# Scaling the softmax probabilities on GpSimd ahead of their transposes, in a conditioned transformer block

### Which function is being tuned?

```python
def reference(x, cond, W_mod, b_mod, W_qkv, W_out, b_out, W1, b1, W2, b2):
    # x (4, 512, 256), cond (4, 256); 16 heads of 64; hidden width 1024; all f32
    mod = silu(cond[:, None, :]) @ W_mod + b_mod
    sh_msa, sc_msa, g_msa, sh_mlp, sc_mlp, g_mlp = split(mod, 6, axis=-1)
    x = x + g_msa * attention(layernorm(x) * (1 + sc_msa) + sh_msa)
    x = x + g_mlp * feed_forward(layernorm(x) * (1 + sc_mlp) + sh_mlp)
    return x

def attention(x):
    q, k, v = split(x @ W_qkv, 3, axis=-1)          # each to (4, 512, 16, 64)
    attn = softmax(einsum('bqhd,bkhd->bhqk', q, k) * 64 ** -0.5, axis=-1)
    return einsum('bhqk,bkhd->bqhd', attn, v).reshape(4, 512, 1024) @ W_out + b_out

def feed_forward(x):
    return gelu(x @ W1 + b1, approximate=False) @ W2 + b2
```

### What does the change do?

GpSimd multiplies each slot's 128x1024 probabilities in place by the reciprocals of their sums, and TensorE's transposes wait for that multiply. VectorE takes the reciprocals in every slot, at its end, where it waits for the slot's exponentials. The spread of reciprocals, its four transposes on TensorE, ScalarE's copy of them and the product on VectorE are gone. The high part of the head output is now a ScalarE copy straight from PSUM at the head of slot 2, and the low part a VectorE subtraction that waits for it ahead of the slot's maximum. GpSimd's preparation of the later weights is cut in quarters, one after each slot's multiply.

```diff
-        recip = sb("recip", [P, QT, 2], F32)
-        one = sb("one", [P, 1], F32)
+        recip = sb("recip", [P, 2, 2], F32)
...
+        o_hi_of = r1[:, 0:NP * T].rearrange("p (n t) -> p n t", n=NP)
+        o_lo_of = r1[:, NP * T:2 * NP * T].rearrange("p (n t) -> p n t", n=NP)
...
-        recip_rep = sb("recip_rep", [P, QT, 2, DH], F32)
-        o_norm = sb("o_norm", [P, 2, T], F32)
...
         def _(pool):
             nc.gpsimd.memset(ident[:, :], 0.0).then_inc(wrest_step, 1)
             nc.gpsimd.memset(ones[:, :], 1.0)
-            nc.gpsimd.memset(one[:, :], 1.0)
             nc.gpsimd.memset(w_scale[:, :], WS)
             nc.gpsimd.memset(bias_rows[:, :, :], 0.0)
             pool.wait_ge(wrest_step, 1)
             nc.gpsimd.affine_select(out=ident[:, :], in_=ident[:, :], compare_op=ALU.not_equal, fill=1.0, base=0,
                                     pattern=[[-1, P]], channel_multiplier=1).then_inc(consts_ready, 1)
-            def wrest_part(i):
+            def wrest_part(i, quarter):
                 raw, hi, lo = ((wout_raw, wout_hi, wout_lo), (w1_raw, w1_hi, w1_lo), (w2_raw, w2_hi, w2_lo))[i]
-
+                n = PAIRS * D // 4
+                part = slice(n * quarter, n * (quarter + 1))
+                hi, lo = (w[:, :, :].rearrange("p c n -> p (c n)")[:, part] for w in (hi, lo))
                 pool.wait_ge(wrest_hi_ready, i + 1)
-                nc.gpsimd.tensor_tensor(raw, raw, w_scale[:, :].to_broadcast([P, PAIRS * D]), ALU.mult).then_inc(wrest_step, 1)
-                pool.wait_ge(wrest_step, i + 2)
-                nc.gpsimd.tensor_tensor(lo[:, :, :].rearrange("p c n -> p (c n)"), raw, hi[:, :, :].rearrange("p c n -> p (c n)"),
-                                        ALU.subtract).then_inc(wrest_ready, 1)
+                nc.gpsimd.tensor_tensor(raw[:, part], raw[:, part], w_scale[:, :].to_broadcast([P, n]), ALU.mult).then_inc(wrest_step, 1)
+                pool.wait_ge(wrest_step, 4 * i + quarter + 2)
+                nc.gpsimd.tensor_tensor(lo, raw[:, part], hi, ALU.subtract).then_inc(wrest_ready, 1)
             def pair(j, u):
-                if exists(j, back=1):
-
-
-                    pool.wait_ge(recip_ready, j)
-                    if exists(j, back=2):
-                        pool.wait_ge(recip_turned, j - 1)
-                    nc.gpsimd.tensor_tensor(recip_rep[:, :, :, :].rearrange("p t h d -> p (t h) d"),
-                                            recip[:, :, :].rearrange("p t h -> p (t h)").unsqueeze(2).to_broadcast([P, 2 * QT, DH]),
-                                            one[:, :].unsqueeze(2).to_broadcast([P, 2 * QT, DH]),
-                                            ALU.mult).then_inc(recip_rep_ready, 1)
-                if exists(j, back=2):
-
-                    n = j - 2
-                    b, h = (n // PAIRS, n % PAIRS)
-                    pool.wait_ge(o_norm_ready, j - 1)
-                    nc.gpsimd.tensor_copy(o_hi[:, b, h, :], o_norm[:, u, :]).then_inc(o_hi_ready, 1)
-                    pool.wait_ge(o_hi_ready, j - 1)
-                    nc.gpsimd.tensor_tensor(o_lo[:, b, h, :], o_norm[:, u, :], o_hi[:, b, h, :], ALU.subtract).then_inc(o_lo_ready, 1)
-                if isinstance(j, int) and 1 <= j < FIRST:
-                    wrest_part(j - 1)
+                for qt in range(QT):
+                    s = QT * j + qt
+                    if exists(j):
+
+                        pool.wait_ge(recip_ready, s + 1)
+                        nc.gpsimd.tensor_tensor(probs[:, qt % 2, :, :], probs[:, qt % 2, :, :],
+                                                recip[:, qt % 2, :].unsqueeze(2).to_broadcast([P, 2, T]),
+                                                ALU.mult).then_inc(probs_scaled, 1)
+                    if isinstance(j, int) and 1 <= j < FIRST:
+                        wrest_part(j - 1, qt)
             over_pairs(pool, pair)
...
                 for qt in range(QT):
                     s = QT * j + qt
                     back = 1 if qt < 2 else 0
+                    if qt == 2 and exists(j, back=2):
+
+                        act.wait_ge(vals_made, KC * (j - 1))
+                        nc.scalar.activation(o_hi_of[:, j - 2, :], ps_vals[:, :], ACT.Copy).then_inc(o_hi_ready, 1)
                     if exists(j, back=back):
-                        if qt == 2 and exists(j, back=2):
-
-                            act.wait_ge(vals_made, KC * (j - 1))
                         turn_part(s - 2, u if qt >= 2 else 1 - u, (qt + 2) % QT)
                     if qt == 0 and exists(j, ahead=1):
                         k_part(j + 1)
...
                         nc.scalar.activation(v_hi[:, 2 * u:2 * u + 2, :, :],
                                              ps_proj[:, :].rearrange("p (k w m) -> p k w m", k=2, w=2), ACT.Copy,
                                              scale=1 / WS).then_inc(v_hi_ready, 1)
-                    if qt == 2 and exists(j, back=1):
-                        act.wait_ge(recip_turned, j)
-
-                        nc.scalar.activation(o_norm[:, 1 - u, :], ps_proj[:, :], ACT.Copy).then_inc(recip_T_ready, 1)
                     if exists(j):
                         act.wait_ge(max_ready, s + 1)
                         for h in range(2):
...
                     s = QT * j + qt
                     if qt == 2 and exists(j, back=2):
-                        dve.wait_ge(vals_made, KC * (j - 1))
-                        dve.wait_ge(recip_T_ready, j - 1)
-                        nc.vector.tensor_tensor(o_norm[:, u, :], ps_vals[:, :], o_norm[:, u, :], ALU.mult).then_inc(o_norm_ready, 1)
+                        dve.wait_ge(o_hi_ready, j - 1)
+                        nc.vector.tensor_tensor(o_lo_of[:, j - 2, :], ps_vals[:, :], o_hi_of[:, j - 2, :],
+                                                ALU.subtract).then_inc(o_lo_ready, 1)
                     if exists(j):
                         dve.wait_ge(scores_made, s + 1)
                         nc.vector.tensor_reduce(neg_max[:, qt % 2, :], ps_scores[qt % 2][:, :, :], AX.X, ALU.max,
...
                                                     ps_turn[:, h, :].rearrange("p (k q) -> p k q", k=KC),
                                                     probsT_hi[:, tu, h, :, tq * P:(tq + 1) * P],
                                                     ALU.subtract).then_inc(turn_lo_ready, 1)
-                    if qt == 0 and exists(j, back=1):
-
-                        dve.wait_ge(probs_ready, QT * j)
-                        if exists(j, back=2):
-                            dve.wait_ge(recip_rep_ready, j - 1)
-                        nc.vector.reciprocal(recip[:, :, :], sums[:, 1 - u, :, :]).then_inc(recip_ready, 1)
                     if qt == 0 and exists(j, ahead=1):
                         k_part(j + 1)
                     if qt == 1 and exists(j, ahead=1):
...
                         dve.wait_ge(v_hi_ready, j + 1)
                         lo_of(v_lo[:, 2 * u:2 * u + 2, :, :], ps_proj[:, :].rearrange("p (k w m) -> p k w m", k=2, w=2), 1 / WS,
                               v_hi[:, 2 * u:2 * u + 2, :, :], v_lo_ready)
+                    if exists(j):
+
+                        dve.wait_ge(probs_ready, s + 1)
+                        if qt >= 2 or exists(j, back=1):
+                            dve.wait_ge(probs_scaled, s - 1)
+                        nc.vector.reciprocal(recip[:, qt % 2, :], sums[:, u, qt, :]).then_inc(recip_ready, 1)
                     if isinstance(j, int) and j == NP and qt == QT - 1:
                         dve.wait_ge(xr_loaded, 16)
                         start[0] = count[0]
...
                         ins.then_inc(scores_made, 1)
                     if exists(j, back=1 if qt < 2 else 0):
-                        pe.wait_ge(probs_ready, s - 1)
+                        pe.wait_ge(probs_scaled, s - 1)
                         for h in range(2):
                             if qt != 2 or exists(j, back=1):
                                 pe.wait_ge(turn_lo_ready, 2 * (s - 3) + h + 1)
...
                     if qt == 2 and exists(j, back=1):
-                        pe.wait_ge(recip_rep_ready, j)
-                        pe.wait_ge(q_lo_ready, j + 2 if exists(j, ahead=1) else NP)
                         if not exists(j):
                             pe.wait_ge(v_lo_ready, NP)
-                        for t in range(QT):
-                            ins = nc.tensor.transpose(ps_proj[:, t * P:(t + 1) * P],
-                                                      recip_rep[:, t, :, :].rearrange("p h d -> p (h d)"), ident[:, :])
-                        ins.then_inc(recip_turned, 1)
-
-
                         pe.wait_ge(turn_lo_ready, 2 * QT * j)
                         pe.wait_ge(v_lo_ready, j)
                         if isinstance(j, int) and j == 1:
                             pe.wait_ge(xnT_lo_ready, DC * B)
                         if exists(j, back=2):
-                            pe.wait_ge(o_norm_ready, j - 1)
```

(12 more changed lines are left out.)

### Where does the old version spend its time?

How to read it: one execution, slowest core, us unless ns; L and a number is a source line. 1 busy time by engine, 2 the same in 40 slices (tenths; PEclk the granted TensorE clock), 3 DMA queues, 4 the chain that set the end, 5 groups by cost and what they waited for, 6 DMA issues and landing times.

```text
span 681.1 us, 13556 instructions
## 1 busy us (share of the span) xinstructions
PE 639.7 (94%) x4322; PEld 399.6 (59%) x4322; DVE 513.0 (75%) x853; ACT 455.4 (67%) x1007; POOL 114.9 (17%) x112
## 2 busy tenths in 40 slices
PE   5868876999999999999999999999999999999996
PEld 4544443555555556565555556556555776777755
DVE  6878899788887888888878888887888555555552
ACT  3469764778887878788777878877788416343360
POOL 0002635111211112122111211211122210000000
PEclk9989887999999999999999999999999999999999
DMA  8672110122221112322111122211111400000000
GB/s 271 216 209 48 47 31 16 48 56 67 55 52 46 46 46 50 71 55 55 46 46 46 46 68 58 58 46 46 46 47 46 126 1 1 32 1 31 0 32 32
DMA packets 42438, 39.92 MB, mean 59 GB/s; under 512 B 7080, under 2 KB 40880, under 8 KB 42416
## 3 DMA queue, kind: packets, MB, share of 16 engines
q1 hardware_dynamic: 42416, 39.62, 22.1%
HBM read 12.34 MB, written 2.10 MB: 21 GB/s over the span
## 4 chain that ended last, share of the span: by engine, by line
PE 84%; DVE 4%; SPq 4%; ACT 4%; issue 2%; DMA 2%; ACTq 0%; DVEq 0%
PE ps_scores L911 16%; PE ps_turn L921 15%; PE ps_vals L868 14%; PE ps_proj L800 8%; PE ps_proj L802 7%; PE ps_proj L801 7%; PE ps_scores L802 4%; PE ps_scores L801 4%; PE ps_scores L800 4%; DVE wqkv L609 2%; PE ps_proj L953 2%; SPq L301 1%; DMA r<-in_L_cond_W_mod_dram 1%; PE ps_vals L802 1%; PE ps_vals L800 1%
## 5 line engine op out<-in xcount | busy, mean ns | idle before, releaser
L676 DVE TENSOR_REDUCE neg_max<-ps_scores 128x2 f32<-128x1024 f32 x128 | 156.1, 1219 | 31.6 <-PE ps_scores L911 31.6
L493 ACT ACTIVATE r<-ps_scores,neg_max 128x512 f32<-128x512 f32 x256 | 173.7, 691 | 1.0 <-DVE neg_max L676 1.0
L685 DVE TENSOR_TENSOR r<-ps_turn,r 128x512 f16<-128x512 f32 x256 | 164.1, 682 | 8.4 <-ACT r L437 8.3
L437 ACT ACTIVATE r<-ps_turn 128x512 f16<-128x512 f32 x256 | 139.6, 600 | 36.8 <-PE ps_turn L921 32.9
L911 PE MATMUL ps_scores<-r 128*128 128x512 f16 x512 | 134.0, 385 | 11.4 <-DVE wqkv L609 5.7
L921 PE MATMUL ps_turn<-ident,r 128*128 128x128 f32 x1024 | 136.0, 276 | 8.8 <-DVE r L685 8.8
L921 PEld LDWEIGHTS ps_turn<-ident,r 128*128 128x128 f32 x1024 | 121.5, 143 | 36.1 <-issue 11.8
L911 PEld LDWEIGHTS ps_scores<-r 128*128 128x128 f16 x512 | 42.6, 98 | 81.7 <-issue 46.6
L868 PE MATMUL ps_vals<-r,v_hi 128*64 128x512 f16 x512 | 80.1, 393 | 2.4 <-DVE xnT_lo L615 1.8
L373 POOL TENSOR_TENSOR recip_rep<-recip,one 128x512 f32<-128x512 f32 x32 | 33.2, 1038 | 274.0 <-DVE recip L694 274.0
L626 DVE SCALAR_TENSOR_TENSOR r<-ps_proj,r 128x512 f16<-128x512 f32 x63 | 43.5, 690 | 15.3 <-ACT r L431 10.2
(11 more groups left out here) (123 smaller groups left out, 956.5 us busy)
## 6 DMA issues: line engine op xcount, KB each, us to landing
r<-r SPq DMA_DIRECT2D x128, 128.0 KB, 2.4
r<-r SPq DMA_DIRECT2D x128, 64.0 KB, 2.0
r<-in_L_cond_W_qkv_dram SPq DMA_DIRECT2D x2, 1152.0 KB, 7.2
r<-in_x_dram SPq DMA_DIRECT2D x4, 512.0 KB, 6.7
r<-in_L_cond_W_dram SPq DMA_DIRECT2D x2, 1024.0 KB, 14.2
wqkv<-in_x_dram SPq DMA_DIRECT2D x1, 2048.0 KB, 8.2
out_dram<-wqkv SPq DMA_DIRECT2D x8, 256.0 KB, 2.2
r<-in_L_cond_W_mod_dram SPq DMA_DIRECT2D x1, 1024.0 KB, 6.6
```

Of the source, the lines that this page charges most:

```text
L437: nc.scalar.activation(probsT_hi[:, u, h, :, qt * P:(qt + 1) * P], ps_turn[:, h, :].rearrange("p (k q) -> p k q", k=KC), ACT.Copy).then_in ...
L493: e = nc.scalar.activation(probs[:, qt % 2, h, :], ps_scores[qt % 2][:, h, :], ACT.Exp, bias=neg_max[:, qt % 2, h:h + 1], accum_out=sums[: ...
L676: nc.vector.tensor_reduce(neg_max[:, qt % 2, :], ps_scores[qt % 2][:, :, :], AX.X, ALU.max, negate=True).then_inc(max_ready, 1)
L685: nc.vector.tensor_tensor(probsT_lo[:, tu, h, :, tq * P:(tq + 1) * P], ps_turn[:, h, :].rearrange("p (k q) -> p k q", k=KC), probsT_hi[:, ...
```

### How long did it take before?

| | |
|---|---|
| time, median of 3 | 683.47 us (681.33 to 688.78) |
| span of the profiled execution | 681.1 us |
| TensorE busy | 639.7 us (94%) |
| VectorE busy | 513.0 us (75%) |
| ScalarE busy | 455.4 us (67%) |
| GpSimd busy | 114.9 us (17%) |
| the chain that ended last, TensorE's share | 84% |
| ScalarE copy of a 128x512 transposed tile (L437) | 600 ns, 256 times |
| VectorE reciprocal of a pair's sums, 128x8 (L694) | 192 ns |
| GpSimd's spread of reciprocals in two pairs that follow each other starts at | 299.99 and 314.91 us, a pair in 14.92 us |
| scores of slots 1, 2, 3, 0 and 1 in that stretch start at | 299.82, 303.73, 306.78, 310.71 and 314.82 us |
| last exponentials of slots 1, 2 and 3 end at | 304.99, 308.14 and 312.91 us |
| first weight load of their transposes, two slots on, at | 307.44, 311.36 and 315.48 us |

### Faster or slower?

Slower: a run takes 3.8% more time than it did.

The changed kernel takes 709.23 us (708.22 to 710.13), the kernel before beside it 682.59 us. The ratio is 1.038, with a 95% interval of 1.034 to 1.043: slower. The profiled execution has a span of 707.4 us against 681.1.

A forecast was written before the change was run, and what follows sets the result against it. TensorE was taken to bound the attention, busy 149.75 of 150 us. 683.5 us before, plus 13 for steady pairs, plus 5 for first pairs, minus 1 at the end, gave about 701 us, range 684 to 718.

The forecast's parts named there:

- TensorE as the bound: In the attention TensorE is the bound, busy 149.75 of 150 us at full clock.
- The value of the removed transposes: Four transposes of reciprocals leave TensorE, 0.60 us a pair; 32 pairs would give about 17 us back.
- The order on VectorE: Slot 2's maximum and the transposed tile's low parts come late; slot 3's transposes wait, 0.65 to 1.0 us a pair.
- The loop through the reciprocals: Other slots: maximum waits for previous exponentials and their reciprocal, closing a loop of 15.1 to 15.9 us a pair against 14.92.
- GpSimd just fits: GpSimd's multiply takes about 1.9 us a slot; reciprocal and multiply need about 2.2 of 2.5 to 3.2 us available.
- The first pairs: GpSimd waits for a weight's high part ahead of the next slot's multiply, and TensorE with it: about 5 us.
- The end: The end of the kernel gains 1 us.
- The other side: VectorE's waits fit into slack, TensorE stays busy, only the transposes go: about 668 us; chance of faster 0.12.

The follow-up runs named there:

- the late weights moved: Changed kernel with GpSimd's quarters of the late weights moved to slots 7 to 15, where their high part is already there: 706.4 us.
- the head output untied: Changed kernel, but high-part copy and low-part subtraction read another SBUF tile, TensorE not waiting for the low part, head outputs left out: 748.0 us, ratio 1.093.

### Why was the prediction right in its direction and range, and which of its steps missed?

The prediction was 701 us, with a range of 684 to 718; 709.2 us were measured, against 682.6 before. The direction was forecast for the right reason in outline: the moved work holds TensorE up in slot 2 and slot 3. That the time lies in the range is in part luck. The sum was 13 us for the steady pairs, 5 for the first pairs and -1 for the end; measured were 19.1, 4.4 and 2.8 us, and in each of the three the main mechanism was another than the forecast one.

**The main cause.** The steady pairs make 19.1 of the 26.3 us, and they are slower because the head output leaves PSUM by a longer way, not because the probabilities are scaled. The high part is a ScalarE copy that stands behind slot 1's exponentials, the low part is a VectorE subtraction behind the copy, and the next pair's first value products must wait for it. This way takes 3.46 us from the end of q's projection, while TensorE has only 2.61 us of other work for that time. A steady pair went from 14.96 to 15.69 us. With reciprocals and multiply left out and this way kept, the pair stayed at 15.69 us, and the kernel took 698.9 us. So the scaling is 10.3 us of the changed kernel's time, 9.2 us of them by the end of the fifth pair.

The two causes do not add up. With the scaling kept and the way taken off TensorE's path (the low part later on VectorE, the first value products in slot 3), the pair took 15.30 us and the kernel 697.8 us: now the multiply held it. With both taken away it was 14.98 us a pair and 671.8 us in all. So either change alone wins 10 to 11 us, and both together 37.

**TensorE as the bound: right.** It was busy 149.75 of 150 us, so each wait that the change put into it counted in full. The value of the removed transposes was put at about 17 us over 32 pairs, from the 0.60 us that they were busy. In the chain of waits they hold 0.44 us a pair, so about 14 us. That figure was too large.

**The order on VectorE: right place, wrong wait.** The forecast was that the maximum of slot 2 and the low parts of the transposed tile come late, and that the transposes of slot 3 pay 0.65 to 1.0 us a pair for it. These transposes pay 0.21 us. The larger wait, 0.86 us a pair, is that of the first value products, which stand ahead of these transposes in TensorE's order and wait for the low part of the head output. The prediction had the time at which that low part starts, and did not ask who writes its PSUM tile next.

**The loop through the reciprocals: wrong as a cause.** The forecast was that in the other slots VectorE's maximum waits for the previous exponentials and their reciprocal, and that this closes a loop of 15.1 to 15.9 us a pair, likely 13 us over 28 pairs. The measured 15.69 us lies in it, but 19.1 us over 26 pairs is more than the likely value, and the reciprocals have no part in it: the kernel without any of them had the same pair. Added alone to the kernel before, the waits for the exponentials cost 0.20 us a pair.

**GpSimd just fits: right in the steady pairs, wrong in the last.** The multiply was put at 1.9 us and takes 1.89. In slot 2 it ends 0.99 us before its transposes in slot 3. Most of this room, 0.86 us, is there only because slot 2 is held up by the wait for the low part. With that wait gone and the value products moved to slot 3, the transposes waited 0.80 us a pair for the multiply. In the last pair, where no projections for a next pair fill the slots, they waited for it in the changed kernel itself, as shown under the end below.

**The first pairs: size right, cause largely missed.** 5 us were forecast, and 4.4 us were lost by the end of the fifth pair. But without the scaling that pair ends 9.2 us earlier, 4.8 us ahead of the kernel before. So the scaling costs 9.2 us there and the rest of the change gives 4.8 back; what in it does so was not tested. With the forecast cause removed, the wait for a weight's high part ahead of the next multiply, the fifth pair ended 0.9 us earlier. Another part is seen in VectorE's operations with both inputs in SBUF, which take longer while GpSimd works. In the timeline of the changed kernel:

```profile
41.33 1.89 POOL L368 TENSOR_TENSOR r<-r,recip 128x1024 f32<-128x1024 f32 x1 [3.19 <-DVE recip L685]
...
42.29 1.48 DVE L598 TENSOR_TENSOR xnT_lo<-r,xnT_hi 128x512 f16<-128x512 f32 x1
```

and the same subtraction in the kernel before, with GpSimd idle:

```profile
40.79 0.69 DVE L615 TENSOR_TENSOR xnT_lo<-r,xnT_hi 128x512 f16<-128x512 f32 x1
```

From 28 to 125 us these subtractions and those of the projection weights take 7.3 + 24.6 = 31.9 us after, 4.1 + 21.5 = 25.6 us before, and 4.1 + 15.8 = 19.9 us with the scaling left out. How much of the 12 us between the first and the last ends up in the time was not measured by itself.

**The clock in the first pairs.** It was also granted at half in longer stretches. The windows view of 60 to 70 us, before and then after (the last numbers are clock, DMA share and GB/s):

```profile
60.00:70.00 10.00, 5.83 (x41) 3.42 (x42) 8.58 (x13) 8.83 (x17) 4.65 (x2) 1.00 0.11 28
```

```profile
60.00:70.00 10.00, 4.94 (x18) 2.42 (x18) 7.87 (x10) 4.55 (x8) 5.69 (x5) 0.50 0.09 21
```

TensorE stands at 1.2 GHz there in place of 2.4, with less work done. From 30 to 120 us the clock averaged 0.81, against 0.91 before and 0.92 without the scaling. The clock may be a result of TensorE's waiting or a cause of the loss; no run separates the two, and this stays open.

**The end: wrong.** A gain of 1 us was forecast from the shorter way to the last low part. Between the 31st pair's end and the end of the kernel 2.8 us were lost. About 1.7 us of them lie in the last pair, 14.0 us in place of 12.3. Its trace has the wait for the multiply and the wait for the low part, 0.72 and 0.84 us:

```profile
547.89 1.09 PE L904 MATMUL ps_turn<-ident,r 128*128 128x128 f32 x8 [0.72 <-POOL r L368]
...
552.63 0.62 PE L851 MATMUL ps_vals<-r,v_hi 128*64 128x512 f16 x4 [0.84 <-DVE r L655]
```

Without the scaling the last pair took 13.0 us. The other 1.2 us lie behind it. There the changed kernel's profiled execution had the clock at half from 691.3 to 694.7 us, after TensorE had waited 2.17 us for VectorE. The kernel with the late weights moved had the same wait and kept the full clock. In it, and with the scaling left out, with the value products moved, and with both, the part behind the last pair took 146.1 to 146.2 us in place of 147.8. So this stretch cost about 1.7 us of the profiled execution; why the clock fell was not tested.

**The other side.** The way to a faster kernel was given as 668 us, if only the removed transposes counted (683.5 less the 17 us is 666.5). A kernel without scaling, with the low part later and the first value products in slot 3, took 671.8 us, but with a pair of 14.98 us: the 0.44 us of the transposes did not come back there either, and the gain was in the first pairs.

### What carries over to other kernels?

When a step that frees a PSUM tile is given to another engine, write down the whole way from the last writer to the next one, with each engine's place in its own order, and compare it with the work that the bound engine has in between: 3.46 us against 2.61 us decided here. In the steady pairs the engine that got the large new work (1.89 us in each slot) was not what held the pair, and the two small moved instructions were. After one wall is taken away, look for the next one before promising the gain: behind the wait of 0.86 us stood one of 0.80 us. And judge a change in each stage by itself: the same scaling that cost nothing in a steady pair cost 9.2 us in the first five.

### What did the runs show of the hardware?

A VectorE subtraction of 128x512 with two inputs in SBUF took 0.69 us with GpSimd idle, 1.48 us when it began 0.96 us into a GpSimd multiply of 1.89 us, and 1.98 us on average when it began 0.4 to 0.5 us into the multiply in every steady pair, with the head output untied:

```profile
L656 DVE TENSOR_TENSOR r<-gates,r 128x512 f32 x18 | 35.6, 1976 | 9.8 <-ACT r L459 9.8
```

The durations look like a slowdown, but they are a wait. In the changed kernel and in the run with the head output untied, each such subtraction that began inside a multiply of 128x1024 ended 0.54 to 0.56 us after the multiply did, whenever it had begun: at 43.77 us after a multiply that ended at 43.22, and at 303.49 after one that ended at 302.94. The multiply kept its 1.89 us. Once, with the head output untied, the subtraction began 0.16 us before the multiply: then it took 0.67 us, and the multiply 2.26. So the one that began later seems to stand nearly still until the other is through.

The subtractions with one input in PSUM kept their time beside the same multiply: 0.69 us for the low part of the head output, and 681 ns on average for the low parts of the transposed tile, against 682 before. The Trainium skill, in "GPSIMD Engine Reference", section "Key points", says that GpSimd shares its SBUF interfaces with VectorE and contends with VectorE instructions that have two SBUF inputs; these rows agree. It fits this that the changed kernel's steady pairs show no slower VectorE operation although GpSimd's busy time rose from 114.9 to 270.1 us, and that its first pairs do.
